# Window attention on one core: v computed in two column tiles and written directly into the block-diagonal tile

**Profiler page.** How to read it: one execution, slowest core, us unless ns; L and a number is a source line. 1 busy time by engine, 2 the same in 40 slices (tenths; PEclk the granted TensorE clock), 3 DMA queues, 4 the chain that set the end, 5 groups by cost and what they waited for, 6 DMA issues and landing times. The chain is left out here.

```text
span 5807.1 us, 259520 instructions
## 1 busy us (share of the span) xinstructions
PE 5405.4 (93%) x103687; PEld 4312.7 (74%) x103687; DVE 4213.6 (73%) x8904; ACT 4118.9 (71%) x9010; POOL 3941.2 (68%) x2071
## 2 busy tenths in 40 slices
PE   7999999999999999999999999999999999799887
PEld 5777777777777777777777777777777777688776
DVE  5787887777887888888878888878887778233333
ACT  5777777777777777777777777777777777455554
POOL 5787887877887887888878888878887778100000
PEclk9999999999999999999999999999999999899999
DMA  3444444444444444444444444444444444799998
GB/s 105 145 151 146 151 151 149 150 145 144 151 151 145 153 149 150 151 150 153 149 146 151 149 153 152 151 150 149 151 153 146 144 148 146 285 415 415 398 369 324
DMA packets 533944, 1050.50 MB, mean 181 GB/s; under 512 B 89490, under 2 KB 291202, under 8 KB 533890
## 3 DMA queue, kind: packets, MB, share of 16 engines
q1 hardware_dynamic: 533890, 1049.75, 54.6%
HBM read 522.97 MB, written 314.70 MB: 144 GB/s over the span
## 5 line engine op out<-in xcount | busy, mean ns | idle before, releaser
L302 POOL TENSOR_TENSOR lg<-lg,mx 113x784 f32<-113x784 f32 x1024 | 1563.2, 1527 | 698.2 <-DVE mx L619 695.7
L613 DVE TENSOR_TENSOR lg<-s_bank,bias 113x784 f32<-113x784 f32 x1024 | 991.9, 969 | 737.6 <-PE s_bank L384 677.1
L470 ACT ACTIVATE pT<-p_bank 98x784 f32<-98x784 f32 x1024 | 844.1, 824 | 441.0 <-PE p_bank L368 432.0
L619 DVE TENSOR_REDUCE mx<-lg 113x16 f32<-113x784 f32 x1024 | 993.4, 970 | 56.9
L368 PE MATMUL p_bank<-identity,lg 113*98 113x113 f32 x8192 | 969.7, 261 | 3.6 <-ACT ou L482 2.1
L368 PEld LDWEIGHTS p_bank<-identity,lg 113*98 113x98 f32 x8192 | 842.8, 128 | 6.4 <-POOL lg L302 3.4
L275 POOL TENSOR_TENSOR rs<-tok_var,minus_half 112x14 f32<-112x14 f32 x261 | 676.3, 2591 | 225.7 <-DVE tok_var L571 215.7
L398 PE MATMUL p_bank<-pT,va 98*32 98x49 f32 x32768 | 574.3, 210 | 254.4 <-DMA va<-vv 250.9
L398 PEld LDWEIGHTS p_bank<-pT,va 98*32 98x32 f32 x32768 | 437.7, 110 | 404.6 <-issue 187.7
L290 POOL TENSOR_TENSOR acc<-acc,usq 112x896 f32<-112x896 f32 x256 | 728.4, 2845 | 0.0
L883 ACT ACTIVATE y<-bbank,c_col,a_col 128x256 f32<-128x256 f32 x816 | 460.3, 564 | 351.2 <-PE bbank L845 314.1
(11 more groups left out here) (107 smaller groups left out, 9438.7 us busy)
## 6 DMA issues: line engine op xcount, KB each, us to landing
xr<-x_rec SPq DMA_DIRECT2D x102, 2048.0 KB, 15.8
va<-vv SPq DMA_DIRECT2D x1024, 196.0 KB
x_rec<-rec SPq DMA_DIRECT2D x256, 784.0 KB, 4.4
xs<-in_x SPq DMA_DIRECT2D x256, 392.0 KB, 4.4
rec<-in_x SPq DMA_DIRECT2D x256, 392.0 KB, 4.4
rden<-rden_rows SPq DMA_DIRECT2D x256, 392.0 KB
out<-yo SPq DMA_DIRECT2D x98, 1024.0 KB, 11.3
dsp<-den SPq DMA_DIRECT2D x256, 24.5 KB
```

Of the source, the lines that this page charges most:

```text
L302: nc.gpsimd.tensor_tensor(lv, lv, mx[d % 2][:, :, None].to_broadcast([QR, NH * GP, N]), ALU.subtract).then_inc(shifted, 1)
L470: nc.scalar.activation(pT[d % 2][:, :].rearrange("p (w n) -> p w n", n=N), p_bank[0:N2, :, :].rearrange("p g (w n) -> p (g w) n", n=64)[:, ...
L613: nc.vector.tensor_tensor(lg[d][:, :, :, :], s_bank[0:QR, :, 0:GP * N2].rearrange("p j (g e) -> p j g e", g=GP), bias[:, :, None, :].to_br ...
L619: nc.vector.tensor_reduce(mx[d % 2][:, :], lg[d][:, :, :, :].rearrange("p j g (h m) -> p (j g h) m", m=N), AX_X, ALU.max).then_inc(max_rea ...
```

**Starting point.**

| what | before |
|---|---|
| median of 3 runs | 5773.68 us |
| profiled execution, its own time | 5809.23 us |
| its span in the profile | 5807.1 us |
| TensorE busy in 2000 to 3000 us | 950.01 us |
| VectorE, ScalarE, GpSimd busy there | 810.28, 748.70, 806.13 us |
| granted TensorE clock there | 0.99 of full speed |
| share of the DMA engines there | 0.48 |

**Computes.**

```python
q = (xw @ w_q).reshape(-1, N, NH, HS).transpose(0, 2, 1, 3) * scale     # N = 49 tokens of a window
k = (xw @ w_k).reshape(-1, N, NH, HS).transpose(0, 2, 1, 3)
v = (xw @ w_v).reshape(-1, N, NH, HS).transpose(0, 2, 1, 3)
attn = jnp.einsum('bhnd,bhmd->bhnm', q, k)
attn = jax.nn.softmax(attn + bias[None], axis=-1)
o = jnp.einsum('bhnm,bhmd->bhnd', attn, v)
o = o.transpose(0, 2, 1, 3).reshape(-1, N, Cc) @ w_o + b_o
```

**Change tried.** v is computed window by window in two column tiles of TensorE: even heads' values land on partitions 0 to 48 and odd heads' on 64 to 112. ScalarE copies each half to its rows and columns of `va`; `vv` and the four DMAs a strip are gone. So that keys agree with those rows, the scores `lg` keep 64 columns for each head, of which 49 are used and the rest are zeroed once; the transposes turn 113 columns instead of 98, and `pT`, `ones2` and `va` have 113 rows.

```diff
-                sp.wait_ge(evac["v"], 2 * (s + 2))
-                for h in range(2):
-                    for i in range(2):
-                        sp.dma_start(va[1 - par][h * N:h * N + N, i, :, :, :, :],
-                                     vv[i * N:i * N + N, h, :, :, :, :]).then_inc(va_in[1 - par], 16)
...
                 elif what == "v":
-                    for i in range(4):
-                        pr = 4 * part + i
-                        mm = nc.tensor.matmul(dst[0:N2, :].rearrange("p (h q e) -> p h q e", h=2, q=4)[:, :, i, :],
-                                              xT[:, 2 * pr:2 * pr + 2, :], wv[:, :], start=True, stop=True)
+                    for i in range(NW // 2):
+                        for h in range(2):
+                            mm = nc.tensor.matmul(dst[64 * h:64 * h + N, 64 * i:64 * i + 64],
+                                                  xT[:, NW // 2 * part + i, :], wv[:, 64 * h:64 * h + 64], start=True,
+                                                  stop=True, skip_group_check=True, tile_position=(0, 64 * h))
...
-                                mm = nc.tensor.transpose(p_bank[0:N2, g, 128 * j:128 * j + QR],
-                                                         lg[(d - 2) % 4][:, j, g, :], identity[0:QR, 0:QR])
+                                mm = nc.tensor.transpose(p_bank[0:QR, g, 128 * j:128 * j + QR],
+                                                         lg[:, (d - 2) % 4, g, j, :, :]
+                                                         .rearrange("p h m -> p (h m)")[:, 0:QR],
+                                                         identity[0:QR, 0:QR])
...
                         if d == 2:
-                            pe.wait_ge(va_in[par], 16 * 4 * nth(half, par))
+                            pe.wait_ge(evac["v"], 2 * (s + 1))
...
                 elif what == "v":
                     if part == 0:
-
-                        if exists(strip - 1):
-                            act.wait_ge(va_in[par], 16 * 4 * nth(half, par))
                         at_least(act, av_psum, DS * (strip - 1))
 
-                    places = [[VROW, N2], [VROW // 2 + HS, 2], [2 * HS, NW], [1, HS]]
-                    ins = nc.scalar.activation(
-                        bass.AP(vv, part * VROW // 4, places),
-                        src[0:N2, :].rearrange("p (h e d) -> p h e d", h=2, d=HS), ACT.Copy)
+                    for h in range(2):
+                        rows = slice(64 * h, 64 * h + N)
+                        ins = nc.scalar.activation(
+                            va[1 - par][rows, NW // 2 * part:NW // 2 * (part + 1), :, h, :]
+                            .rearrange("p w j d -> p (w j) d"),
+                            src[rows, :].rearrange("p (e d) -> p e d", d=HS), ACT.Copy)
```

More of the change, by code:

```diff
@@ L29 @@
 SPC = ST // 14
-VROW = NW * HP * 2 * HS * 2 // 2
 REC = 2 * C
@@ L112, in phase_a @@
         kB = [sb(f"kB{i}", [C, NW, 2, N]) for i in range(2)]
-        vv = sb("vv", [N2, 2, NW // 2, HP, 2, HS])
-        va = [sb(f"va{i}", [N2, 2, NW // 2, HP, 2, HS]) for i in range(2)]
-        ones2 = sb("ones2", [N2, 2 * HS])
+        va = [sb(f"va{i}", [QR, NW, HP, 2, HS]) for i in range(2)]
+        ones2 = sb("ones2", [QR, 2 * HS])
         ou = [sb(f"ou{i}", [C, ST]) for i in range(2)]
@@ L123, in phase_a @@
         x2T = sb("x2T", [C, ST])
-        lg = [sb(f"lg{i}", [QR, HP, GP, N2]) for i in range(4)]
+        lg = sb("lg", [QR, 4, GP, HP, 2, 64])
         mx = [sb(f"mx{i}", [QR, NH * GP]) for i in range(2)]
-        pT = [sb(f"pT{i}", [N2, GP * HP * N2]) for i in range(2)]
+        pT = [sb(f"pT{i}", [QR, GP * HP * N2]) for i in range(2)]
         s_bank = ctx.enter_context(nc.psum_tensor("s_bank", [128, HP, 512], F32))
@@ L139, in phase_a @@
         bo_added = sem("bo_added")
-        va_in = [sem("va_in0"), sem("va_in1")]
         rec_out = [sem("rec_out0"), sem("rec_out1")]
@@ L237, in body @@
                         .then_inc(rden_in, 16)
-                if exists(s + 1):
-                    sp.wait_ge(evac["v"], 2 * (s + 2))
-                    for h in range(2):
-                        for i in range(2):
-                            sp.dma_start(va[1 - par][h * N:h * N + N, i, :, :, :, :],
-                                         vv[i * N:i * N + N, h, :, :, :, :]).then_inc(va_in[1 - par], 16)
             bodies(sp, body)
@@ L255, in _ @@
             nc.gpsimd.memset(eps[:, 1, :], C * LN2_EPS).then_inc(setup, 1)
-            nc.gpsimd.memset(vv[:, :, :, :, :, :], 0.0).then_inc(setup, 1)
+            for i in range(2):
+                nc.gpsimd.memset(va[i][:, :, :, :, :], 0.0).then_inc(setup, 1)
+            nc.gpsimd.memset(lg[:, :, :, :, :, :], 0.0).then_inc(setup, 1)
             nc.gpsimd.memset(bn[:, :, :, :], 1.0).then_inc(setup, 1)
@@ L259, in _ @@
             nc.gpsimd.memset(acc2[:, :, :], 0.0).then_inc(setup, 1)
-            nc.gpsimd.memset(ones2[:, 0:HS], 0.0).then_inc(setup, 1)
-            nc.gpsimd.memset(ones2[:, HS:2 * HS], 1.0).then_inc(setup, 1)
+            nc.gpsimd.memset(ones2[:, :], 0.0).then_inc(setup, 1)
             pool.wait_ge(setup, NSETUP - 2)
-            nc.gpsimd.memset(ones2[0:N, 0:HS], 1.0).then_inc(setup, 1)
-            nc.gpsimd.memset(ones2[0:N, HS:2 * HS], 0.0).then_inc(setup, 1)
+            for h in range(2):
+                nc.gpsimd.memset(ones2[64 * h:64 * h + N, HS * h:HS * h + HS], 1.0).then_inc(setup, 1)
             pool.wait_ge(setup, NSETUP)
@@ L300, in body @@
                         pool.wait_ge(max_ready, DS * s + d + 1)
-                        lv = lg[d][:, :, :, :].rearrange("p j g (h m) -> p (j g h) m", m=N)
+                        lv = lg[:, d, :, :, :, 0:N].rearrange("p g j h m -> p (g j h) m")
                         nc.gpsimd.tensor_tensor(lv, lv, mx[d % 2][:, :, None].to_broadcast([QR, NH * GP, N]),
@@ L383, in body @@
                                 for j in range(HP):
-                                    mm = nc.tensor.matmul(s_bank[64 * i:64 * i + N, j, N2 * g:N2 * g + N2],
+                                    mm = nc.tensor.matmul(s_bank[64 * i:64 * i + N, j, :]
+                                                          .rearrange("p (h e) -> p h e", h=2)[:, :, N * g:N * g + N],
                                                           qT[par][32 * j:32 * j + 32, N * w:N * w + N],
@@ L398, in body @@
                                 mm = nc.tensor.matmul(p_bank[32 * j:32 * j + 32, 0, N * w:N * w + N],
-                                                      vals[:, w % 2, GP * ((d - 2) % 4) + w // 2, j, :, :],
+                                                      vals[:, WB * ((d - 2) % 4) + w, j, :, :],
                                                       pT[d % 2][:, col:col + N], start=True, stop=True,
@@ L470, in body @@
                         nc.scalar.activation(pT[d % 2][:, :].rearrange("p (w n) -> p w n", n=N),
-                                             p_bank[0:N2, :, :].rearrange("p g (w n) -> p (g w) n", n=64)[:, :, 0:N],
+                                             p_bank[0:QR, :, :].rearrange("p g (w n) -> p (g w) n", n=64)[:, :, 0:N],
                                              ACT.Exp).then_inc(p_ready, 1)
@@ L612, in body @@
                         at_least(dve, t_psum, b - 3)
-                        nc.vector.tensor_tensor(lg[d][:, :, :, :],
-                                                s_bank[0:QR, :, 0:GP * N2].rearrange("p j (g e) -> p j g e", g=GP),
-                                                bias[:, :, None, :].to_broadcast([QR, HP, GP, N2]),
+                        nc.vector.tensor_tensor(lg[:, d, :, :, :, 0:N].rearrange("p g j h m -> p g (j h) m"),
+                                                s_bank[0:QR, :, :].rearrange("p j (h e) -> p (j h) e", h=2)
+                                                [:, :, 0:GP * N].rearrange("p a (g m) -> p g a m", g=GP),
+                                                bias[:, None, :, :].to_broadcast([QR, GP, HP, N2])
+                                                .rearrange("p g j (h m) -> p g (j h) m", h=2),
                                                 ALU.add).then_inc(biased, 1)
@@ L619, in body @@
                         nc.vector.tensor_reduce(mx[d % 2][:, :],
-                                                lg[d][:, :, :, :].rearrange("p j g (h m) -> p (j g h) m", m=N),
+                                                lg[:, d, :, :, :, 0:N].rearrange("p g j h m -> p (g j h) m"),
                                                 AX_X, ALU.max).then_inc(max_ready, 1)
@@ L641 @@
 NCONST = 7 + 2 * WS
-NSETUP = 12
+NSETUP = 13
 NMADE = 9
```

**Effect.** Change in run time: +13.3%.

The changed kernel takes 6547.46 us (median of 4, 6539.31 to 6552.66) against 5777.11 us for the kernel before: 1.1334 times the time, 95% interval 1.1307 to 1.1361. The profiled execution took 6546.52 us, its span is 6544.4 us.

A forecast was written before the change was run, and what follows sets the result against it. TensorE was taken to set the pace in the attention phase. From 5774 us, less 235 for the DMA wait, plus 50 (v), 33 (transposes) and 5 (memsets), came 5627 us, put at 5605, range 5540 to 5675.

The forecast's parts named there:

- what it adds on TensorE's path: On TensorE, v's 32 short matmul records for 8 add 50 us and the transposes' wider weights 33 us.
- its sum of 5627 us: Whole kernel: 5774 less 235 for the DMA wait, plus 50, 33 and 5 us, gives 5627 us.
- The gain: Before the attention-times-value matmuls, the wait for the DMA filling va closes: at most 0.92 us a strip, 235 us.
- its likeliest case: Whole kernel: 5605 us, put below the sum of 5627 us.
- its two allowances for TensorE: In the attention phase, v's matmuls 0.2 us a strip (50 us) and the transposes 0.13 us a strip (33 us).
- The rival: v's two column tiles don't overlap, each v part doubles to 1.94 us, kernel about 6070 us; chance of slower 0.09.
- the allowance of 0.1 us: Each v part on TensorE takes 0.1 us more than 0.97 us to the next group: 0.2 us a strip.
- The transposes: On TensorE, 113 weight columns instead of 98 cost 4 ns each, times 32: 0.13 us a strip, 33 us.
- ScalarE's copies: ScalarE's v copy becomes two instructions of some 390 ns each, 0.37 us more a strip.
- stays off the path: ScalarE, about 75% busy in the attention phase, takes 0.37 us more a strip without delaying TensorE.
- The larger memsets: At the kernel's start, larger memsets add about 5 us.

The follow-up runs named there:

- the third experiment: The kernel before with only TensorE's loop head moved late in a fetch block, 224 places in front of it: 7035.51 us, 1.2158 of the kernel before.

**Why the prediction was wrong, and where it was right.**

**The main cause.** The kernel became slower because TensorE's loop of two strips had to be fetched again in every pass. In the changed kernel 9 instruction packets of 16,384 bytes come in each pass, the record of the loop's closing branch lasts 5.26 us (0.21 us in the kernel before), TensorE's matmuls stand still for 4.9 us, and those behind the hole run at half clock (granted 0.50 from 2012.40 to 2016.40 us); the pass takes 44.36 us. With only the loop's head moved to the start of a fetch block (a block is what one packet brings), the same instructions run with no packet, no hole and a pass of 37.15 us, and the kernel takes 5659.98 us; with only an instruction added at the loop's head that announces the closing branch, it takes 5659.41 us. The difference between the passes, 7.21 us a pass times the loop's 124 passes, is 894 us; the two kernels' medians differ by 887 us. With only the loop's head of the kernel before moved late in a block, that kernel went from 5790.3 to 7035.51 us. So it isn't the new tiles, the copies or the data path, and the change's own work makes the kernel faster, by about 2.2% (ratio 0.9778, 0.9745 to 0.9812).

**The cost of a hole.** 4.9 us of the 7.21 are idle time. The rest is the clock: from the transposes behind a hole to those of the next batch it took 6.23 us (2012.46 to 2018.69), mostly at half clock (0.54 granted from 2012.40 to 2018.60 us), and with the head moved 3.92 us for the same groups (2025.22 to 2029.14): 2.3 us more.

**How the change came to it.** It made v from 32 float32 matmuls a strip where there were 8, and a float32 matmul leaves two weight loads and two matmuls in the trace (a pass has 868 records of each kind after, 772 before): 96 instructions a strip, 192 a pass, 1,596 to 1,788. The trace shows packets of 16,384 bytes, 9 a pass, and 5.26 us at the branch.

How many instructions a block holds the third experiment gives, 256: in the kernel before with 224 places in front of its loop's head, a second hole (3.05 us in the pass shown) stands behind exactly 32 records of TensorE in each pass. So 1,788 instructions touch 7 blocks only from the first five places of a block and 8 from anywhere else, and 1,596 touch 7 from most places and 8 with 224 places in front. Both kernels whose head was placed fit this: the changed one with its head at a block's start didn't fetch, and the one before with its head late did. Where the heads lie in the two kernels as built, and in the one with the announced branch, isn't known from the runs; that the changed kernel touches 8 blocks is the likely case, not shown. Why a loop of 8 blocks doesn't stay loaded is open too, and so is what the ninth packet of a pass brings and why the announcement ends the fetches.

**The step that failed** was "what it adds on TensorE's path": the prediction listed streaming time and weight columns, and took 32 short records for 8 long ones as a question of columns and overlap alone. It didn't count instructions against the loop, so the refetch stood at nothing in its sum of 5627 us; it cost 887 us (6547.46 against 5659.98 us). The page of before had the quantity in sight: 38 packets in the whole execution, none of them in a pass between 1000 and 4000 us, meant that the loop of before was never fetched again, which was a state that could be lost.

**The gain was right in kind.** The prediction put the wait for the DMA into va at 0.92 us a strip, all of it to be saved. In the changed kernel it went to 0.1 us in 2000 us. With the fetch cured by the placed head the kernel saves 130 us (5790.3 less 5659.98); the prediction's sum had 147 us, its likeliest case 169 us. It had stepped down from the sum because its two allowances for TensorE seemed more likely too big than too small; with the fetch cured, v cost 0.13 us and the transposes 0.27 us a strip, 0.40 us where 0.33 was allowed, so the step went the wrong way. Against that, the times from group start to group start, 2000 to 4000 us, show 1.00 us a strip saved ahead of attention times v (the 0.92 us was the idle time alone) and 0.07 us in the output projection.

**The rival was wrong.** The prediction's way to a slower kernel was that the two column tiles don't overlap and a v part doubles to 1.94 us. A part took 1.03 us with the fetch cured, 0.06 us more than before; the allowance of 0.1 us was a little too big.

**The transposes** with 113 weight columns were put at 4 ns each more, 0.13 us a strip. Four groups took 0.88, 0.80, 0.89 and 0.79 us in a strip with the fetch cured against 0.77 us each (0.78 once) before, about 0.27 us a strip, twice the allowance.

**ScalarE's copies** were mis-sized: each of the two is still 512 columns wide and takes 592 ns, not 390, so a part takes 1.20 us instead of 0.60. That this "stays off the path" is also not quite right. The seven xn transposes, whose last three write the bank that the second part's copy reads, took 0.77 us before and take 0.92 us with the fetch cured. The fifth starts 0.19 us after the fourth where it was 0.10 us, and in one strip it starts at 2026.59 us, right after that copy's end at 2026.54 us. The profile names no releaser there, but it does in the loop's lead-in, in the first strip:

```profile
42.19 0.60 PE L324 MATMUL h_bank<-identity,xn 112*128 112x112 f32 x4
43.55 0.51 PE L324 MATMUL h_bank<-identity,xn 112*128 112x112 f32 x3 [0.76 <-ACT va L450]
```

By these times the copies cost about 0.15 us a strip (0.92 less 0.77) on TensorE's path, some 40 us, where the prediction had none.

**The larger memsets** at the start were put at 5 us, an estimate from no row. TensorE's first matmul starts at 14.21 us in the kernel before and at 19.58 us in the changed one with its loop's head moved, 5.4 us later.

**What to carry to other kernels.**

Before a change that splits matmuls into smaller ones inside a hardware loop, count the instructions of the loop on TensorE: here a v part took 1.03 us against 0.97 with the fetch cured, yet the 192 instructions more a pass came with 7.21 us a pass until the head was moved. Compare the instruction queue's packets in the two pages; where they go up as here (38 to 1,149) and idle time stands under "issue" right behind the loop's branch (4.9 us a pass), suspect that the loop is fetched anew in each pass, and the first trials are to place the loop's head or to announce its branch, before any of the work is changed: they took this kernel from 6547.46 to 5659.98 and 5659.41 us. A time measured without that can hide that the change itself is a good one, here about 2.2% faster under a 13% loss.

**What the runs showed of the hardware.**

Where TensorE's loop starts was worth far more here than the change to its body: 5790.3 or 7035.51 us for the same instructions of work (1,596 a pass), depending on the place of the loop's head alone. Between 1000 and 4000 us TensorE's loop ran its passes without one instruction packet with 1,596 instructions (the kernel before), 1,788 (the changed one with its head moved) and 1,789 (the one with the announced branch); with 9 packets a pass it ran with 1,596 (head late in a block) and 1,788 (the changed kernel as built).

In one pass of the changed kernel (closing branch at 2007.15 us), the hole ends 5.3 us after the closing branch began, though the first two packets began 0.95 and 0.99 us after it and took 1.5 and 2.1 us; what fills the remaining time stays open.
